# 25 products of a zeroed tile on TensorE around the first transposes

**Trace summary.** One profiled execution on the slowest core, in us unless ns is written; L12 is line 12 of the kernel. 1 busy time (PEld: TensorE's weight loads), 2 busy tenths in 40 slices (PEclk: granted clock), 3 DMA queues, 4 the chain that ended last, 5 costly groups with the idle time before them and its releaser, 6 DMA issues.

```text
span 884.4 us, 12198 instructions
## 1 busy us (share of the span) xinstructions
PE 861.8 (97%) x3712; PEld 693.1 (78%) x3712; DVE 768.5 (87%) x1411; ACT 545.1 (62%) x871; POOL 272.7 (31%) x486
## 2 busy tenths in 40 slices
PE   5989999999999999999999999999999999999996
PEld 3778878887888878888788887888878888888885
DVE  6888998999989889898989989898898989978674
ACT  5486674856658485574856658385574856647662
POOL 3543404223150332404223151332404223141233
PEclk9999999999999999999999999999999999999999
DMA  9012543233443315343243443325343243431002
GB/s 338 7 49 43 100 95 82 73 85 47 95 95 77 83 30 118 72 95 83 66 88 47 95 95 74 83 33 115 75 92 84 67 89 48 96 49 47 1 1 95
DMA packets 254999, 68.74 MB, mean 78 GB/s; under 512 B 237440, under 2 KB 237440, under 8 KB 254464
## 3 DMA queue, kind: packets, MB, share of 16 engines
q1 hardware_dynamic: 254976, 68.46, 34.6%
HBM read 22.29 MB, written 16.78 MB: 44 GB/s over the span
## 4 chain that ended last, share of the span: by engine, by line
PE 86%; DVE 8%; DVEq 2%; issue 2%; ACT 1%; POOL 1%; DMA 1%; SPq 0%; POOLq 0%
PE kr L284 14%; PE kr L286 13%; PE kr L285 13%; PE av L286 13%; PE av L284 13%; PE av L285 13%; DVE mix_lo L951 2%; DVEq L851 2%; DVE mixf L947 1%; DVE smalls L850 1%; PE zb L284 1%; PE zb L285 1%; PE zb L286 1%; PE bb L285 1%; PE bb L284 1%
## 5 line engine op out<-in xcount | busy, mean ns | idle before, releaser
L1319 POOL TENSOR_TENSOR smalls<-smalls 128x2 f32<-128x2 f32 (+2 forms) x118 | 43.2, 366 | 387.0 <-DVE smalls L852 386.9
L850 DVE BATCH_NORM_STATS2 smalls<-x 128x6 f32<-128x512 f32 x192 | 129.8, 676 | 4.8 <-DMA x<-in_x_dram 3.6
L1372 POOL TENSOR_TENSOR x<-x,sig 128x512 f32<-128x512 f32 x60 | 78.3, 1316 | 171.0 <-ACT sig L529 171.0
L529 ACT ACTIVATE sig<-sig,smalls 128x512 f32<-128x512 f32 x60 | 47.1, 808 | 106.7 <-POOL smalls L1330 106.7
L284 PE MATMUL kr<-mix_hi,wk_hi 128*128 128x512 f32 x256 | 101.7, 397 | 2.1 <-issue 1.2
L284 PE MATMUL av<-wv_hi,ka_hi 128*128 128x512 f32 x256 | 101.4, 396 | 0.0
L284 PE MATMUL av<-wd_hi,xT_hi 128*128 128x512 f32 x256 | 101.4, 396 | 0.0
L285 PE MATMUL av<-wv_lo,ka_hi 128*128 128x512 f32 x256 | 101.2, 396 | 0.0
L286 PE MATMUL av<-wv_hi,ka_lo 128*128 128x512 f32 x256 | 101.2, 395 | 0.0
L285 PE MATMUL av<-wd_lo,xT_hi 128*128 128x512 f32 x256 | 101.1, 395 | 0.0
L286 PE MATMUL av<-wd_hi,xT_lo 128*128 128x512 f32 x256 | 101.0, 395 | 0.0
(11 more groups left out here) (130 smaller groups left out, 1871.8 us busy)
## 6 DMA issues: line engine op xcount, KB each, us to landing
x<-in_x_dram SPq DMA_DIRECT2D x15, 1024.0 KB, 5.4
out_dram<-x SPq DMA_DIRECT2D x15, 1024.0 KB, 4.5
xTs<-xn SPq DMA_DIRECT2D x224, 64.0 KB, 2.3
x1T<-x1n SPq DMA_DIRECT2D x224, 64.0 KB, 2.3
x<-in_x_dram SPq DMA_DIRECT2D x4, 256.0 KB, 3.9
x<-in_w_d_dram SPq DMA_DIRECT2D x1, 1024.0 KB, 9.9
xTs<-in_w_v_dram SPq DMA_DIRECT2D x1, 1024.0 KB, 11.7
sig<-in_w_r_dram SPq DMA_DIRECT2D x1, 1024.0 KB, 13.4
```

Source lines behind the costliest of these rows:

```text
L529: return nc.scalar.activation(out_ap, in_ap, ACT.Identity, bias=nmr[:, kind, tb:tb + 1], scale=rstd[:, kind, tb:tb + 1])
L850: v.bn_stats(stats[:, kind, tb % 2, :], in_ap).then_inc(bn[kind], 1)
L1319: g.tensor_tensor(vare[:, kind, s], mv[:, kind, s, 1], epsilon[:, 0:blocks], ALU.add).then_inc(ve[kind], 1)
L1372: g.tensor_tensor(x1[:, par, tb, :], x1[:, par, tb, :], sig[:, tb, :], ALU.add).then_inc(y_done, 1)
```

**Starting point.**

| | before |
|---|---|
| median of 3 runs | 886.52 us (886.32 to 886.88) |
| profiled execution, its time / its span | 886.24 us / 884.4 us |
| PE busy | 861.8 us, 97% of the span |
| DVE busy | 768.5 us, 87% |
| ACT busy | 545.1 us, 62% |
| POOL busy | 272.7 us, 31% |
| granted TensorE clock, whole span | 0.998 |

**Task.**

```python
def attn(x):        # A, Wb, bb, Wc, bc, Wd, bd, Wdelta, bdelta
    delta = softplus(x @ Wdelta + bdelta)                 # z, 512 -> 128
    A_bar_log = delta * -softplus(A)
    B_bar = delta * (x @ Wb + bb)                         # b, 512 -> 128
    cum = clip(cumsum(A_bar_log, axis=1), -20, 20)
    shifted = concatenate([zeros, cum[:, :-1]], axis=1)
    h = exp(cum) * cumsum(B_bar * exp(-shifted), axis=1)
    return h @ Wc + bc + x @ Wd + bd

def ffn(x):
    x_prev = concatenate([zeros, x[:, :-1]], axis=1)
    xr, xk = mu_r * x + (1 - mu_r) * x_prev, mu_k * x + (1 - mu_k) * x_prev
    return sigmoid(xr @ W_r.T) * (square(relu(xk @ W_k.T)) @ W_v.T)

x = x + layernorm(attn(layernorm(x)))
x = x + layernorm(ffn(layernorm(x)))
```

**Modification.** GpSimd first fills a quarter of the tile mix_lo with zeros. TensorE waits for that and multiplies it by itself, 128x128 by 128x512 in fp32r, into the bank of b: 15 times ahead of the transposes of block 0 of tile 0, twice ahead of each of blocks 1, 2 and 3, and 4 times behind block 3, ahead of z. The first real product into the bank of b starts a new sum, and the mixer writes mix_lo later.

```diff
--- before.py
+++ after.py
@@ -112,6 +112,7 @@
 
         s_vec, s_w = sem("vectors_loaded"), [sem(f"weight{i}_loaded") for i in range(9)]
         s_stored = [sem("stored_even"), sem("stored_odd")]
+        s_blank = sem("blank_ready")
         s_ident, s_const, s_asoft = sem("ident_ready"), sem("constants_ready"), sem("a_softplus")
         s_whi, s_wlo = [sem(f"weight{i}_hi") for i in range(9)], [sem(f"weight{i}_lo") for i in range(9)]
         s_bias = sem("bias_ready")
@@ -160,6 +161,7 @@
         SPLIT = {0: (wdelta_hi, wdelta_lo), 1: (wb_hi, wb_lo), 2: (wd_hi, wd_lo), 3: (wc_hi, wc_lo),
                  6: (wk_hi, wk_lo), 7: (wr_hi, wr_lo), 8: (wv_hi, wv_lo)}
         CONSTANTS = 8
+        BLANKS = (15, 2, 2, 2, 4)
 
         def turned_by_dma(t):
 
@@ -327,6 +329,11 @@
                 three(av_bank[tb][:, :], [(h_hi[:, hs], h_lo[:, hs], wc_hi[:, :], wc_lo[:, :])],
                       first=False).then_inc(att_ready, 1)
 
+            def keep_clock(k):
+                pe.wait_ge(s_blank, 1)
+                for _ in range(BLANKS[k]):
+                    pe.matmul(b_bank[:, :], mix_lo[:, 0, 0:P], mix_lo[:, 0, :], start=True, stop=True)
+
             def t1(t, tb):
                 if t == 0 and tb == 0:
                     pe.wait_ge(s_ident, 2)
@@ -385,10 +392,15 @@
                                           for f in range(CH)]).then_inc(v_ready, 1)
 
             def first():
+                keep_clock(0)
                 t1(0, 0)
+                keep_clock(1)
                 t1(0, 1)
+                keep_clock(2)
                 t1(0, 2)
+                keep_clock(3)
                 t1(0, 3)
+                keep_clock(4)
                 proj_z(0)
                 proj_b(0)
                 att_x(0, 0)
@@ -1351,6 +1363,9 @@
                 staged, hi, lo = part(n, c)
                 g.tensor_tensor(lo, staged, hi.bitcast(F32), ALU.subtract).then_inc(s_wlo[n], 1)
 
+            def blank():
+                g.memset(mix_lo[:, 0, :].bitcast(F32), 0.0).then_inc(s_blank, 1)
+
             def identity():
                 g.memset(ident[:, :], 0.0).then_inc(s_ident, 1)
                 pool.wait_ge(s_ident, 1)
@@ -1372,6 +1387,7 @@
                 g.tensor_tensor(x1[:, par, tb, :], x1[:, par, tb, :], sig[:, tb, :], ALU.add).then_inc(y_done, 1)
 
             def first():
+                blank()
                 identity()
                 ln1_scales(0, 0)
                 ln1_scales(0, 1)
```

**After the run.** New time over old: 0.9971, so close to no change.

The changed kernel takes 884.12 us (median of 8 runs, 883.36 to 884.16) beside 886.60 us (8 runs, 886.27 to 887.53) before: 2.48 us less, a ratio of 0.9971 with a 95% interval of 0.9962 to 0.9980. The profiled execution took 884.13 us with a span of 882.3 us, where the one before took 886.24 us with 884.4 us.

The account below looks back on a forecast made before the run. TensorE and the head of the DVE stream were taken to share the bound; transposes 0.7 plus z 1.6 made 2.3 us, capped at 2.1, less 0.2: 1.9 us off 886.5, so 884.6 us, range 883.8 to 886.4.

Parts of the forecast that it names:

- The products of z: Start of z in tile 0: eight products go from 0.43 to 0.23 us apart, saving 1.6 us.
- The transposes: Last four transposes of tile 0, ahead of z: 1.13 us falls to 0.44 us, saving 0.7 us.
- The cap on the path behind: Products into av need the last wd_lo, behind DVE's clamp of z, at about 19.9 us: gain at most 2.1 us.
- The 0.2 us for later waits: Taken off the gain for waits on GpSimd and weights later in the kernel: 0.2 us.
- The level over the pauses: TensorE's clock, raised near 5 us by the 15 blanks, should outlast the pause before tile 0's transposes.
- The strongest way to slower: Clock low again at the transposes, blanks delay z by over a microsecond: about 887.8 us; chance of slower 0.05.

**Why the prediction was right, and which of its steps missed.**

**The main cause.** The kernel became 2.48 us faster (884.12 beside 886.60 us, ratio 0.9971, interval 0.9962 to 0.9980) because TensorE stood at its high level of 2.4 GHz when the first real products came. The change had added 25 blanks, products of a zeroed tile whose result nobody reads: 15 ahead of the first transposes of tile 0, three pairs between the four groups of transposes, and four ahead of z. With the memset kept and the 25 blanks gone the kernel took 886.58 us, that of before; with the blanks kept but 64 columns wide it took 886.09 us, no clear gain. In the traces the 24 products of z and b take 5.59 us after the change and 7.12 us before, 1.53 us less, and the last transposes 0.46 us less; another 0.5 us, an earlier start of the last block, may be chance. The direction and the range (883.8 to 886.4 us) held; the forecast of 884.6 us was 0.5 us too high. That it came so near is in part luck: one term was too large, a cap was too low, a lead was missing, and the ten blanks behind the head, to which the forecast gave no part in the gain, turned out to be what it needs.

**The products of z.** The forecast took eight products at 0.43 us down to 0.23 us, 1.6 us. Measured: 1.53 us. This term held.

**The transposes.** The forecast took 1.13 us down to 0.44 us for the last group of four, 0.7 us. Measured: 1.13 to 0.67 us, 0.46 us, so this term was 0.2 us too large. The 0.44 us was read from transposes that follow other products without a gap; a group that starts after a wait is longer in the chain at the high level too, 0.66 us at 46.78 us in the kernel before.

**The cap on the path behind.** The forecast held VectorE's cut of the last part of Wd back at about 19.9 us; the products into av could gain at most 2.1 us by that, and took off 0.2 us more for later waits. This step failed. The rows of VectorE in the kernel before, the two cuts ahead of the clamp of z and the clamp:

```profile
17.29 1.29 DVE L1005 TENSOR_TENSOR wd_lo<-x,wd_hi 128x512 fp32r<-128x512 f32 x2
19.48 0.75 DVE L889 TENSOR_SCALAR soft<-zb,vecs 128x512 f32<-128x512 f32 x1 [0.90 <-PE zb L286]
```

The forecast let the clamp move up by the 0.90 us that it waited for z, and held the work ahead of it where it was. That work moved up too, by 0.94 us (17.29 to 16.35 for the two cuts), as it stands behind the last xT_lo, which came earlier. So the clamp moved up by 1.91 us (19.48 to 17.57) and the last cut by 1.92 us (20.15 to 18.23); the cut was done at 18.91 us, before the last product of b, and held nothing up. The products into av started 2.48 us earlier, and so did the first product of k (55.42 beside 57.90 us). The 0.2 us for later waits was 0.37 us in the two traces (the lead went from 2.48 to 2.11 us).

**The lead that was not forecast.** z also starts earlier because ScalarE's xn of block 3 ended 0.5 us earlier; the transposes of that block start at 11.80 us in place of 12.31. The load of Wdelta released ScalarE at 6.40 us, before at 7.17 us; of these 0.77 us only 0.5 us were left at block 3, as the xn of block 2 now waited 0.20 us for the scales that GpSimd works out. In the traces of the five kernels with 15 blanks at the head (one with narrow ones) the release was at 5.76 to 6.96 us, in the three without at 6.91 to 7.31 us. With so few it may be chance, and the kernel with the head alone had no clear gain (886.52 us) though it was released at 6.66 us; whether the head's work has a hand in it stays open.

**The level over the pauses.** The forecast said that the 15 blanks at the head raise the level near 5 us and that it outlasts the pause before the transposes, since in tile 1 products went on fast after a pause of 1.38 us; the last four blanks were counted as costless, and the pairs appeared only as a possible cost. The rise came near 5.6 us and the level outlasted that pause. As the reason why z would run fast this step failed all the same. With the 15 alone the granted clock fell from 1.00 to 0.50 near 13 us, z started at the 0.43 us pace, and the kernel took 886.52 us. With the ten alone it took 884.49 us, 2.3 us less than before: most of the gain comes without the 15. The pause in dense work, as in tile 1, did not foretell the level after several microseconds of sparse transposes: with the 15 alone TensorE was busy for 1.71 us from 8 to 11 us and for 0.95 us from 11 to 14 us; with all 25 it was 2.60 and 2.24 us, and the clock stayed at 1.00. With the 15 and the last four, or with the 15 and the three pairs, the level fell once in the profiled execution, at about 11 and 14.9 us, and the kernels took 884.51 and 884.46 us. The Trainium skill, page "TensorE: Matmul & The Clock Gate", section "HAM oscillation — how this bites in real kernels", tells of waits between groups of products after which TensorE starts at the low clock again. The trace with the 15 alone agrees in kind: z started at the 0.43 us pace, behind groups of transposes with pauses of 0.56 to 1.49 us.

**The strongest way to slower.** The forecast priced a low level at the transposes at 887.8 us, because slow pairs of blanks delay z. With the ten alone just this happened: z started at 15.72 us, 0.81 us later than before and the latest of all traces here. The price left out that the pairs themselves bring the rise ahead of z (about 13.3 us), so that all 24 products of z and b run fast and win back more than the delay: the first product of k came 0.72 us earlier than before in this execution of 885.63 us. The median of the eleven runs was lower still, 884.49 us; why was not traced.

**What stays open.** How much the head adds to the ten: 884.12 us (883.36 to 884.16) beside 884.49 us (884.16 to 885.80), with intervals of the ratios that overlap (0.9962 to 0.9980 and 0.9972 to 0.9991), and the two were not run side by side. Fewer than 15 at the head, the pairs alone and the last four alone were not tried. With the 15 alone TensorE did little between the head and z, and what it did was transposes: whether the level fell for the idle time or for the kind of work wasn't separated.

**What to carry to other kernels.**

Where TensorE starts behind loads and small steps of other engines, read its pace (start to start of equal products) in the first 20 us; if it is twice as slow as later, wide products into an unused bank can fill its idle slots, and here they were worth most between the real pieces of work and right ahead of the first dense stretch. Raising the clock once and leaving a sparse stretch behind can lose all of it: 15 blanks ahead gained nothing clear, ten behind them, between the transposes and ahead of z, gained 2.3 us (886.77 to 884.49 us). And where a stage starts earlier, a forecast has to move the whole stream of the engine behind it, not only the instruction that waits for it.

**What was not expected of the hardware.**

- The level rises after no fixed delay. The pace rose 3.3 us after z had started in the kernel before and 4.9 us after in the one with the memset but no blanks; from the first of the 15 blanks it took some 4.3 us after the change. The same 15 blanks took from 5.08 us (with the last four) to 5.92 us (alone) in other kernels, so the rise came sooner or later among them. The Trainium skill, page "TensorE: Matmul & The Clock Gate", section "What's actually happening", says that the count of slow products varies from run to run with the phase of a free-running monitor; the traces agree that the count varies, with 7 slow gaps in one execution and 11 in another with the same products, but don't show the reason.
- It also falls late: with the head and the three pairs it fell at 14.9 us, 0.9 us into dense work, in the profiled execution.
- The granted clock in the records reads 1.00 from the start in the kernel before, although its first products run at the 0.43 us pace. In the traces here it shows 0.50 only behind a fall, so before the first rise the pace tells the level.
- Transposes alone didn't raise the level: with the memset but no blanks TensorE transposed for 2.31 + 2.31 us between 8.38 and 13.26 us, then paused for 1.49 us and began z at the low pace. The Trainium skill, same page, section "Part 4: PE-mode transpose", says that transposes don't count as busy in the same way; the trace agrees: pairs of blanks between the transposes brought the rise 4.5 us after the first transpose (8.79 to about 13.3 us, with the ten blanks alone). It doesn't prove it, as products alone took up to 4.9 us.
